# Projections and the attention that uses them in one stage, and the first attention's score products in column tiles

## The edit

`Prepare` now also runs its attention: each engine goes from its projections into the attention with no barrier. Keys are projected ahead of queries, and half 0 (the features of the first two groups of heads) for all columns ahead of half 1. SP loads the first group's keys and queries as soon as the parts are stored, between the stores of later projections. A semaphore `handed` holds back what overwrites the projections' memory: ACT's exponentials, the first division, the second set of constants and the loads of the second group. The value projections are spread over all but the last four steps. In the first attention (`tiled`) each piece, each score product and the turning of the maxima is split into products of 32 output rows, each in its own column tile, and a piece's keys are cut in four about equal parts (400 or 401 columns) for each head, in place of three of 512 and one of 65 for four heads together. The arena's layout follows from this.

```diff
@@ class Project
             def values_at(self, n):
-                total = len(self.value_jobs)
-                return range(n * total // self.steps, (n + 1) * total // self.steps)
+                total, steps = len(self.value_jobs), self.steps - 4
+                return range(min(n, steps) * total // steps, min(n + 1, steps) * total // steps)
+            def wait_read(self, eng):
+                eng.wait_ge(self.rest_ready, self.steps)
+                eng.wait_ge(self.value_staged, len(self.value_jobs))
+            def wait_stored(self, eng, n):
+                eng.wait_ge(self.parts_stored[n % 4], 16 * (n // 4 + 1))
...
         def feature_jobs(w, dst, width, bias=None, turned=None):
...
-                    for c0 in range(0, width, QB) for half in range(KH)]
+                    for half in range(KH) for c0 in range(0, width, QB)]
@@ class Prepare
-                    jobs = (feature_jobs(weights["q2"], q_parts[2], S)
-                            + feature_jobs(weights["kv2"][:, :, 0:D], k_parts_own[2], S))
+                    jobs = (feature_jobs(weights["kv2"][:, :, 0:D], k_parts_own[2], S)
+                            + feature_jobs(weights["q2"], q_parts[2], S))
...
-                self.attention.load_early(eng)
-                self.project.sp(eng)
-                self.attention.wait_early(eng)
+                attention.load_keys(eng, 0, 0, False, attention.k_landed[0])
+                attention.load_values(eng, 0, 0, False, attention.v_landed[0])
+                queries = len(project.jobs) - KH * NB
+                def load_first(n):
+                    if attention.has_own and n == queries:
+                        for m in range(NB):
+                            project.wait_stored(eng, m)
+                        attention.load_keys(eng, 0, 0, True, attention.k_landed[0])
+                    b = n - queries - 2
+                    if 0 <= b < NB:
+                        project.wait_stored(eng, queries + b)
+                        attention.load_queries(eng, b, 0)
+                project.sp(eng, load_first)
+                eng.sem_inc(self.handed, 1)
+                attention.load_values(eng, 0, 0, True, attention.v_landed[0])
+                attention.sp(eng)
...
                 self.project.pe(eng)
+                self.project.wait_read(eng)
+                self.attention.pe(eng)
...
             def pool(self, eng):
+                self.attention.set_ones(eng, 0)
                 self.project.set_values(eng)
...
                 self.project.pool(eng)
+                self.attention.pool(eng)
@@ class Attention
+                self.tiled = not has_own
...
-                    if tiled != (what == "attend"):
+                    if tiled != (what == "attend" or (self.tiled and what != "sums")):
                         tensor, tiled = tensor + drain / 2, not tiled
...
                 for s in range(SPB):
+                    if self.tiled:
+                        n = -(-C // QB)
+                        edges = [C * c // n for c in range(n + 1)]
+                        found += [(j, 1, s, c, [(j, 0, edges[c], edges[c + 1] - edges[c], None)])
+                                  for c in range(n) for j in range(G)]
+                        continue
...
+                def product(dst, lhs, rhs, start, stop):
+                    rows = lhs.shape[-1]
+                    if not self.tiled:
+                        return eng.matmul(dst, lhs, rhs, start=start, stop=stop)
+                    for r in range(0, rows, VW):
+                        end = min(r + VW, rows)
+                        last = eng.matmul(dst[r:end], lhs[:, r:end], rhs, start=start, stop=stop)
+                    return last
...
-                        last = eng.matmul(PS[:, bank, at:at + w], lhs, rhs, start=(x == 0), stop=(x == len(todo) - 1))
+                        last = product(PS[:, bank, at:at + w], lhs, rhs, start=(x == 0), stop=(x == len(todo) - 1))
...
-                    eng.matmul(PS[0:r, bank, q0:QB], self.k[par][0:SCORE_ROWS, j, k0:k0 + r],
-                               self.q[b][0:SCORE_ROWS, j, q0:QB], start=True, stop=True).then_inc(self.scores_ready, 1)
+                    product(PS[0:r, bank, q0:QB], self.k[par][0:SCORE_ROWS, j, k0:k0 + r],
+                            self.q[b][0:SCORE_ROWS, j, q0:QB], start=True, stop=True).then_inc(self.scores_ready, 1)
...
+                eng.wait_ge(self.handed, 1)
                 for what, n, x, bank in self.steps:
                     if what == "score":
                         exponentials(n, *x, bank)
...
                         split_peaks(n)
+                        if n == 1:
+                            eng.wait_ge(self.handed, 1)
+                            eng.wait_ge(self.peaks_split, 2)
+                            self.set_ones(eng, 1)
@@ stages
-                  Prepare(0, attentions[0]), attentions[0],
-                  Prepare(1, attentions[1], outputs[0]), attentions[1],
+                  Prepare(0, attentions[0]), Prepare(1, attentions[1], outputs[0]),
...
-                  Prepare(2, attentions[2]), attentions[2],
+                  Prepare(2, attentions[2]),
```

More of the change, by code:

```diff
@@ L86, in build, with carver @@
         PS = ctx.enter_context(nc.psum_tensor("PS", [P, 8, QB], F32))
-        def carver():
-            at = [0]
+        def carver(start=0):
+            at = [start]
             def take(*shape, dt=F32):
@@ L342, in pool, with sp @@
                                           self.parts[:, m % 4, 1, 0:w], ALU.subtract).then_inc(self.low_ready, 1)
-            def sp(self, eng):
+            def sp(self, eng, after=None):
                 for n in range(self.steps):
@@ L357, in sp @@
                                   self.parts[:, n % 4, :, 0:j["n"]]).then_inc(self.parts_stored[n % 4], 16)
+                    if after is not None:
+                        after(n)
                 for i in range(4):
@@ L530, in __init__ @@
                 self.i, self.attention, self.output = i, attention, output
-                take = carver() if output is None else output.take
+                take = carver(attention.early_end) if output is None else output.take
                 turned = take(KH, S)
@@ L545, in __init__ @@
                     self.tables_loaded = sem("prep1_tables_loaded")
-                    jobs = (feature_jobs(weights["q1"], q_parts[1], S, turned=weights["q1_turned"])
-                            + feature_jobs(weights["k1"], k_parts_own[1], S, turned=weights["k1_turned"]))
+                    jobs = (feature_jobs(weights["k1"], k_parts_own[1], S, turned=weights["k1_turned"])
+                            + feature_jobs(weights["q1"], q_parts[1], S, turned=weights["q1_turned"]))
                     self.project = Project(take, turned, jobs, value_jobs(weights["v1"], v_own[1], S),
@@ L550, in __init__ @@
                 else:
-                    jobs = (feature_jobs(weights["q2"], q_parts[2], S)
-                            + feature_jobs(weights["kv2"][:, :, 0:D], k_parts_own[2], S))
+                    jobs = (feature_jobs(weights["kv2"][:, :, 0:D], k_parts_own[2], S)
+                            + feature_jobs(weights["q2"], q_parts[2], S))
                     self.project = Project(take, turned, jobs,
                                            value_jobs(weights["kv2"][:, :, D:2 * D], v_own[2], S))
-                if attention.has_ctx:
-                    assert take.at[0] <= attention.early_at
+                self.handed = attention.handed
             def sp(self, eng):
+                attention, project = self.attention, self.project
                 if self.output is not None:
@@ L581, in act @@
                 self.project.act(eng)
+                self.attention.act(eng)
             def dve(self, eng):
@@ L588, in dve @@
                 self.project.dve(eng)
+                self.attention.dve(eng)
             def pool(self, eng):
+                self.attention.set_ones(eng, 0)
                 self.project.set_values(eng)
@@ L614, in __init__ @@
                 take = carver()
-                k1, v1 = take(G, self.keys, dt=BF16), take(self.nv, G, VW)
+                k0, v0 = take(G, self.keys, dt=BF16), take(self.nv, G, VW)
                 self.q = [take(G, QB, dt=BF16) for _ in range(NB)]
[L617 to L622, removed]
                 self.peaks = [take(SPB * G, 8) for _ in range(2)]
@@ L627, in __init__ @@
                 self.inverse = [take(SPB, G) for _ in range(2)]
+                self.early_end = take.at[0]
+                self.k, self.v = [k0, take(G, self.keys, dt=BF16)], [v0, take(self.nv, G, VW)]
+                self.probs = [take(G, QB) for _ in range(self.DEEP)]
+                self.sums = [take(QB) for _ in range(2)]
+                self.attended = XN[:] if i != 1 else take(NT, D)
+                self.handed = sem(f"{name}_handed")
                 self.k_landed = [sem(f"{name}_k_landed{i}") for i in range(2)]
```

(45 more changed lines are left out.)

## The computation

```python
x = x + cross_attention(layernorm(x), ctx, ctx)            # attention 0: keys and values of the context alone
x = x + ffn_layer0(layernorm(x))                           # attention 1: causal self-attention with rotary positions, then experts
x = x + cross_attention_1(layernorm(x), ctx)               # attention 2: keys and values of context and sequence, causal on the sequence
x = x + ffn_layer1(layernorm(x))

# each attention, for each head
scores = q @ k.T / sqrt(16)        # masked with -inf in attentions 1 and 2
out = softmax(scores) @ v
```

## Where the time went without the edit

| What | value |
|---|---|
| time, median of 3 runs | 3153.24 us (3147.49 to 3155.53) |
| profiled execution, its own time / its span | 3157.73 / 3156.0 us |
| PE busy over the span | 2847.4 us (90%) |
| DVE, ACT, POOL busy | 1998.3, 1667.5, 339.9 us |
| first, second, third attention begin POOL's constants at | 120.59, 875.52, 1917.35 us |
| window 870 to 901 us: PE busy, PEclk, DMA share | 5.25 us, 0.56, 0.90 |
| window 1870 to 1910 us (third projections): PE busy, DMA share, GB/s | 39.85 of 40 us, 0.81, 253 |
| window 1912 to 1973 us: PE busy, PEclk, DMA share, GB/s | 35.24 us, 0.57, 0.99, 159 |

### One profiled run, no edit

The page is one execution under the profiler, slowest core; times in us unless marked ns, Lnnn a source line. Parts: engine busy times, 40 slices in busy tenths (PEclk is TensorE's granted clock), DMA queues, the critical chain, the costliest instruction groups (busy, mean ns, idle before and its releaser), DMA issues. The chain is left out here.

```text
span 3156.0 us, 45152 instructions
## 1 busy us (share of the span) xinstructions
PE 2847.4 (90%) x16446; PEld 1292.7 (41%) x16447; DVE 1998.3 (63%) x3663; ACT 1667.5 (53%) x3631; POOL 339.9 (11%) x508
## 2 busy tenths in 40 slices
PE   7799999998949999954999846999999999999997
PEld 4233333333523444342666522333343334333354
DVE  4598888872458888441222245888888888886123
ACT  3267777776215676820222121666777777778621
POOL 2200000001511111113000052000000000000000
PEclk9789999999969999967999966899999999999999
DMA  7600201001360220053100159000310220000100
GB/s 238 154 6 11 42 18 30 11 2 47 119 106 11 50 50 17 1 188 105 33 30 30 37 140 180 11 6 6 46 31 6 31 41 11 6 1 1 34 7 20
DMA packets 135965, 151.33 MB, mean 48 GB/s; under 512 B 16144, under 2 KB 115033, under 8 KB 135516
## 3 DMA queue, kind: packets, MB, share of 16 engines
q1 hardware_dynamic: 132700, 140.39, 18.1%
q0 software_dynamic: 3072, 8.39, 0.8%
HBM read 95.91 MB, written 52.24 MB: 47 GB/s over the span
## 5 line engine op out<-in xcount | busy, mean ns | idle before, releaser
L944 DVE TENSOR_REDUCE arena<-PS 128x1 f32<-128x512 f32 (+3 forms) x2784 | 1647.2, 662 | 308.4 <-PE PS L846 306.9
L918 ACT ACTIVATE arena<-PS 128x512 f32<-128x512 f32 (+4 forms) x2944 | 1400.3, 625 | 632.0 <-PE PS L863 631.2
L846 PE MATMUL PS<-arena 96*128 96x512 bf16 (+7 forms) x3824 | 990.1, 331 | 85.1 <-DMA arena<-k_parts_own 54.1
L863 PE MATMUL PS<-arena 99*128 99x512 bf16 (+4 forms) x2944 | 945.9, 372 | 14.8 <-DMA arena<-arena 8.3
L882 PE MATMUL PS<-arena 128*32 128x512 f32 (+4 forms) x5888 | 664.3, 570 | 0.7 <-ACT arena L918 0.4
L846 PEld LDWEIGHTS PS<-arena 96*128 96x128 bf16 x3824 | 332.4, 99 | 611.1 <-DVE arena L944 207.1
L863 PEld LDWEIGHTS PS<-arena 99*128 99x128 bf16 (+1 forms) x2944 | 277.0, 99 | 413.3 <-ACT arena L918 112.9
L882 PEld LDWEIGHTS PS<-arena 128*32 128x32 f32 (+1 forms) x5888 | 155.1, 109 | 307.6 <-issue 220.1
L1439 ACT ACTIVATE arena<-PS 128x352 f32<-128x352 f32 x78 | 36.2, 464 | 330.0 <-PE PS L1382 330.0
L1382 PE MATMUL PS<-arena 128*128 x624 | 203.3, 469 | 2.5 <-DVE arena L1569 2.5
L1029 POOL TENSOR_SCALAR_AFFINE_SELECT arena<-arena 128x512 f32<-128x512 f32 x128 | 81.3, 636 | 880.8 <-ACT arena L918 879.4
(11 more groups left out here) (142 smaller groups left out, 1575.8 us busy)
## 6 DMA issues: line engine op xcount, KB each, us to landing
arena<-q_parts SPq DMA_DIRECT2D x288, 64.0 KB, 2.4
arena<-k_parts_own SPq DMA_DIRECT2D x48, 256.0 KB, 9.4
arena<-k_parts_ctx SPq DMA_DIRECT2D x48, 200.1 KB, 12.3
q_parts<-arena SPq DMA_DIRECT2D x24, 384.0 KB, 2.5
v_own<-arena SPq DMA_DIRECT2D x32, 256.0 KB, 2.8
arena<-v_own SPq DMA_DIRECT2D x8, 1024.0 KB
v_ctx<-arena SPq DMA_DIRECT2D x24, 256.0 KB, 3.2
arena<-v_ctx SPq DMA_DIRECT2D x8, 768.0 KB
```

Source lines behind the costliest of these rows:

```text
L846: last = eng.matmul(PS[:, bank, at:at + w], lhs, rhs, start=(x == 0), stop=(x == len(todo) - 1))
L863: eng.matmul(PS[0:r, bank, q0:QB], self.k[par][0:SCORE_ROWS, j, k0:k0 + r], self.q[b][0:SCORE_ROWS, j, q0:QB], start=True, stop=True).then ...
L918: eng.activation(self.probs[count % self.DEEP][0:r, j, q0:QB], PS[0:r, bank, q0:QB], ACT.Exp, scale=SCALE).then_inc(self.probs_ready, 1)
L944: eng.tensor_reduce(self.peaks[n % 2][:, G * s + j:G * s + j + heads, c], PS[:, bank, 0:self.width(self.pieces[n % NB][k])].rearrange("p ( ...
```

## Forecast, written ahead of the run

The prediction took PE to be idle at the three handovers and the limit inside the first attention: 3153 - 49 (handovers) - 22 (first attention) = 3082 us, range 3045 to 3118.

## On the chip

New time over old: 0.9888, so faster.

The changed kernel takes 3117.97 us, median of four runs (3112.74 to 3122.20), against 3154.30 us for the kernel before in the same comparison: ratio 0.9888, 95% interval 0.9868 to 0.9909, 36 us faster. The profiled execution is the fastest of the four (3112.74 us, span 3111.0 us), and the one of before took 3157.73 us, so the two traces differ by 45 us, 9 us more than the medians do, because the profiled executions lie on the slow side of one kernel's runs and on the fast side of the other's.

A forecast was written before the change was run, and what follows sets the result against it.

The forecast's parts named there:

- the term that put the new cuts of the keys at nothing: First attention: DVE's 64 reductions for 52 add about 1 us a block to 31.7, staying below PE's 36.58.
- The handovers: Three gaps on PE between last projection and first piece, 13.75, 28.57 and 25.51 us: gains 11, 21 and 17, 49 in all.
- For the third: Third handover: DMA already busy for 0.81 of the projections, so part of key and query loads spills over; gain 17 us.
- The column tiles side by side: First attention: streamed columns unchanged, drain at each change between full and tiled products saved, 1.2 to 1.5 us a block, about 22 us.
- The feared pace of 0.116 us for a tile product: First attention, strongest opposing case: bf16 tiles issue at the attends' pace, block 54 us, kernel some 3,600 us; slower given 0.09.
- The stage that projects the context: Stage before the first attention's first `Prepare`; the prediction names no change of time there.

## Afterwards

### Why the prediction was right in its direction and wrong in its size

Forecast were 3082 us, 71 us less; measured are 3118 us, 36 us less in the medians and 45 us in the two profiled executions. The main cause of the gain is that the first keys and queries are loaded while the projections still run: with those loads put back behind the projections, and everything else kept, the kernel took 3151.37 us, ratio 0.9980 to the kernel before in place of 0.9888: all but 7 us of the gain was gone. What failed is the term that put the new cuts of the keys at nothing: they cost 10.8 us.

*The handovers, forecast at 11, 21 and 17 us.* The profiles show 9.8, 20.1 and 11.7 us. The first two were right. For the third the forecast said that part of the loads would not be done in time and PE would wait for them. The loads were to blame, but by another path and with more: the key loads went ahead of the stores of the queries, whose time to landing rose from 3.3 to 11.3 us, ACT stood still for 10.58 us for want of a free buffer, and PE, which no longer waited for a load, had its first piece 14.08 us after the last projection. The forecast had put the barrier, the constants and the loads into one idle time. With the loads late, only some 5 of the 41.6 us that the three handovers gained were left for the barrier and the constants.

*The column tiles side by side*, forecast to stream their columns at the full-width pace and to save the extra time at each change between the two kinds of product, 22 us in all. Right: tiles took 0.450 ns a column and full-width products 0.445, an attend took 1.71 us where it had taken 1.86, and with the tiles but the old cuts of the keys the first attention took 601.7 us from its first piece where it took 620.8 us without tiles, 19.1 us (1.1 us a block in the steady stretch, for 1.2 to 1.5 forecast). The feared pace of 0.116 us for a tile product did not come: they started 0.051 us apart.

*DVE, with 64 reductions a block for 52, "nears PE, but stays below it", and so costs nothing.* This step failed. The new cuts (four about equal parts of the keys in place of three of 512 columns and one of 65) cost 10.8 us: with the old cuts put back under the tiles the first attention took 601.7 us where the changed kernel took 612.5. That left 6.5 us of the tiles' gain against the kernel before, or 8.3 us against the same kernel without tiles. DVE's 0.95 us more a block (347.54/11 to 358.02/11) came out as 0.66 us of block (35.48 to 36.14), though DVE had 3.6 us a block to spare. DVE's busy sum did not tell when PE gets its bank back in an order that is fixed ahead. With half of each reduction left out, in the same order, the block stayed at 36.10 us, and the waits moved from DVE to ACT; with the order laid out for the shorter reductions it came to 34.71 us. So the tiles took the extra time at the changes away and PE, which looks busy for 396.86 of 397.56 us, spends part of what it gained on waiting for banks. That the cuts cost 10.8 us is shown; that they do so through this order is what the two runs with halved reductions point to. The changed kernel's order was itself laid out for the new cuts, by the kernel's time model, and no order made by other rules was tried.

That model could have warned. These are estimates by the kernels' code, worked out with no run: its best plan for the first attention takes 618.5 us before the change, 609.8 after it, 598.0 with the old cuts under the tiles and 567.4 with halved reductions and their own order; measured from the first piece to the next stage were 618.9, 612.5, 601.7 and 572.4 us. It already holds the cost of the new cuts, which the sum of DVE's busy time does not show.

*The stage that projects the context, forecast at nothing.* The new order of jobs and the new spread of values are written in code that this stage shares, and the forecast left it out. The next stage began 5.0 us later (its first transposes at 96.51 us for 91.54); with the two edits taken back for this stage alone they came at 90.99 us, and the kernel took 3112.34 us for 3117.97 (a difference in the totals that is not clear of the scatter; the starts are the better witness).

Against the forecast in the profiles: 15.5 us were missing in the first attention (10.8 of them by the new cuts), 5 us in the context's stage, 5 us in the third handover and 1 us each in the first two, with 2 us gained elsewhere; together 71 became 45. The other 9 us between 45 and 36 are the difference between the profiled executions and the medians.

### What to carry to other kernels

Loads put among the stores that feed them can hide a handover (with the loads put back behind the stores, all but 7 us of the gain was gone), but they stand in the same queue: count what the stores behind them will wait (3.3 us became 11.3 here), and how many buffers the storing engine has. Where the order of an engine's work is laid out ahead, more work for a second engine can cost time even if that engine has slack in its sum: 0.95 us more of DVE cost 0.66 us of a block here, with 3.6 us to spare. So keep the second engine's work as it was, or ask the model that lays out the order, not the busy sums, what a change will cost. An order made for other durations can keep back most of a saving: shorter reductions took the first attention from 612.5 us to 595.4 in the old order and to 572.4 in their own. When a helper is changed, list all the stages that call it (one that was left out cost 5 us here).

### What the runs showed of the hardware

A full-width bf16 product split into four column tiles of 32 output rows loses next to no time here: 17 of them (8 of 512 columns, 9 of 400) started within 3.46 us, 0.450 ns a column where full-width products took 0.445, with four times as many products and weight loads. Leaving the mixture of full and tiled products took 0.15 us off an attend (1.86 to 1.71 us to the next product). There is a gain at its entry too: in the kernel before, the last full-width product ahead of the attend held PE for 0.31 us, where the others in that row follow each other after 0.22 us:

```profile
181.67 0.39 PE L846 MATMUL PS<-arena 96*128 96x512 bf16 x1
181.89 0.38 PE L863 MATMUL PS<-arena 99*128 99x512 bf16 x1
182.20 1.92 PE L882 MATMUL PS<-arena 128*32 128x512 f32 x16
```

In the third handover the DMA engines were busy throughout, but while the key loads ran (six of 256 KB, issued from 1865.93 us on) they moved little. The DMA view of 1866 to 1893 us after the change, in 40 slices:

```profile
DMA  4999999999999999999979999999999999999999
GB/s 182 299 278 212 103 115 146 109 103 146 97 115 127 103 109 127 127 109 103 146 79 100 317 384 407 381 384 302 170 190 346 399 381 372 170 181 243 376 313 206
```

Some 80 to 150 GB/s go through in the stretch of the key loads and up to 407 after it, when the stores that stood behind them land, at the same busy share: a full DMA row in a profile doesn't mean that the bytes per second are at their top.
